# Mixing v with the channel weights in the matmuls that turn it to pixels, and a new order of the steady slot

**Profiler page.** One profiled execution on the slowest core, in us unless ns is written; L12 is line 12 of the kernel. 1 busy time (PEld: TensorE's weight loads), 2 busy tenths in 40 slices (PEclk: granted clock), 3 DMA queues, 4 the chain that ended last, 5 costly groups with the idle time before them and its releaser, 6 DMA issues.

```text
span 1173.6 us, 59489 instructions; the slowest of 8 cores (1169.2 to 1173.6 us)
## 1 busy us (share of the span) xinstructions
PE 1098.7 (94%) x22534; PEld 724.2 (62%) x22534; DVE 919.9 (78%) x3022; ACT 897.1 (76%) x1812; POOL 423.7 (36%) x521
## 2 busy tenths in 40 slices
PE   1899999999999999999999999999999999999975
PEld 0566666666666666666666666666666666666652
DVE  5378877878888887888888778888888888888784
ACT  2358787888778878887888877887888788788866
POOL 2133333333433434333343433343433334343331
PEclk9999999999999999999999989999999999999976
DMA  5132232232233223223322322322322332322210
GB/s 154 41 84 52 74 74 59 71 78 64 66 75 72 62 74 78 61 68 76 75 56 75 76 62 64 71 61 75 78 55 74 76 75 57 76 69 51 59 46 28
DMA packets 127163, 80.39 MB, mean 68 GB/s; under 512 B 87265, under 2 KB 110017, under 8 KB 126785
## 3 DMA queue, kind: packets, MB, share of 16 engines
q1 hardware_dynamic: 125746, 75.63, 26.6%
q10 hardware_dynamic: 1136, 0.96, 0.3%
HBM read 27.29 MB, written 12.58 MB: 34 GB/s over the span
## 4 chain that ended last, share of the span: by engine, by line
PE 84%; ACT 6%; issue 5%; SPq 2%; DVE 2%; DMA 1%; ACTq 0%; POOLq 0%; POOL 0%; DVEq 0%
PE conv_ps L1107 18%; PE conv_ps L1108 17%; PE conv_ps L1110 6%; PE conv_ps L1131 6%; PE wide_ps L1153 6%; PE wide_ps L1171 5%; PE turn_ps L1138 5%; PE wide_ps L1231 4%; ACT p_sp L415 4%; PE wide_ps L1277 3%; PE turn_ps L1185 3%; PE conv_ps L1208 2%; PE conv_ps L1144 2%; PE conv_ps L1138 2%; PE conv_ps L1219 2%
## 5 line engine op out<-in xcount | busy, mean ns | idle before, releaser
L1107 PE MATMUL conv_ps<-xa,conv_a 128*128 128x448 f16 (+2 forms) x1152 | 399.6, 347 | 1.4 <-DVE xb L675 1.4
L1108 PE MATMUL conv_ps<-xb,conv_b 128*128 128x448 f16 (+2 forms) x1152 | 398.6, 346 | 0.0
L1050 POOL TENSOR_TENSOR p_sp<-p_sp,rel_exp 128x512 f32<-128x512 f32 x192 | 238.7, 1269 | 238.4 <-ACT p_sp L415 238.4
L1039 POOL TENSOR_SCALAR xn<-xp,ln_r,ln_nb 128x96 f32<-128x96 f32 x256 | 107.6, 435 | 345.9 <-DVE ln_nb L669 345.9
L1107 PEld LDWEIGHTS conv_ps<-xa,conv_a 128*128 128x128 f16 x1152 | 112.4, 98 | 94.7 <-issue 3.6
L1108 PEld LDWEIGHTS conv_ps<-xb,conv_b 128*128 128x128 f16 x1152 | 113.0, 98 | 86.5 <-issue 1.5
L1059 POOL TENSOR_TENSOR o_sb<-x,fb 96x512 f32<-96x512 f32 x62 | 71.6, 1155 | 156.2 <-DVE fb L909 156.2
L374 ACT ACTIVATE xn<-x_pix,ln_nb,ln_r 128x96 fp8e5<-128x96 f32 x244 | 94.0, 455 | 42.9 <-DVE ln_nb L669 42.9
L477 ACT ACTIVATE hq<-hb 128x1536 fp8e5<-128x1536 f16 x63 | 93.4, 1483 | 35.3 <-DVE hb L849 35.3
L855 DVE TENSOR_REDUCE z_sp<-p_sp 128x24 f32<-128x1536 f32 x63 | 110.4, 1753 | 2.5 <-POOL p_sp L1050 1.3
L849 DVE TENSOR_SCALAR hb<-h,b_f 128x512 f16<-128x512 f16 x189 | 60.2, 371 | 58.0 <-ACT h L460 58.0
(11 more groups left out here) (151 smaller groups left out, 2341.1 us busy)
## 6 DMA issues: line engine op xcount, KB each, us to landing
xp<-x_pix SPq DMA_DIRECT2D x64, 192.0 KB, 3.7
kx<-kn SPq DMA_DIRECT2D x384, 32.0 KB, 2.0
xc<-x_chan SPq DMA_DIRECT2D x64, 192.0 KB, 2.8
out<-o_sb SPq DMA_DIRECT2D x64, 192.0 KB, 2.6
v_sb<-qv_sb SPq DMA_DIRECT2D x64, 64.0 KB, 2.3
v_sb<-v_sb SPq DMA_DIRECT2D x256, 16.0 KB, 2.2
v_sb<-kv_sb SPq DMA_DIRECT2D x64, 64.0 KB, 3.0
xr<-xa SPq DMA_DIRECT2D x128, 28.0 KB, 1.9
```

Source lines behind the costliest of these rows:

```text
L1039: nc.gpsimd.tensor_scalar(xn[0][:, j, :], xp[:, u % XB, j, :], ln_r[:, 0, j:j + 1], ln_nb[:, 0, j:j + 1], ALU.mult, ALU.add).then_inc(done ...
L1050: nc.gpsimd.tensor_tensor(weights, weights, table.unsqueeze(1).to_broadcast([128, NW // 2, 2 * NP]), ALU.mult).then_inc(done["pb"], 1)
L1107: mm(dst, conv_a[:, dy + 1, cols(dx)], shifted(xa), start=(k == 0), stop=False)
L1108: mm(dst, conv_b[:, dy + 1, cols(dx)], shifted(xb), start=False, stop=False)
```

**Starting point.**

| what | value |
|---|---|
| median of 3 runs | 1178.69 us (1177.08 to 1179.32) |
| the profiled execution | 1175.17 us, its span 1173.6 us on the slowest core |
| spans of the 8 cores, granted clock | 1169.2 to 1173.6 us, 0.979 to 0.984 |
| busy: PE, DVE, ACT, POOL | 1098.7 (94%), 919.9 (78%), 897.1 (76%), 423.7 us (36%) |
| PE busy from 120 to 1060 us | 920.27 of 940.00 us |
| chain that ended last | PE 84%, ACT 6%, issue 5%, SPq 2%, DVE 2% |
| one steady slot (first matmul of the third conv tile at 600.70, the next at 617.81) | 17.11 us |
| DVE, mean ns of one: sum of the spatial weights L855, sum of squares L681, second heads L902, hidden bias L849 (3 a slot) | 1753, 662, 746, 371 |
| ACT, mean ns of one: hidden sums L460, spatial exp L415 (3 a slot), normalise L374 (4 a slot) | 1451, 598, 455 |

**Task.**

```python
q, k, v = qkv(layernorm(x))            # 1x1 conv, then depthwise 3x3, on windows of 8x8 pixels
q, k = q / norm(q * scale), k / norm(k)                   # per channel, over the 64 pixels
attn_ch = einsum('bhcn,bhdn->bhcd', q, k) * temperature   # 16x16 per head
attn_sp = einsum('bhcn,bhcm->bhnm', q, k) + bias          # 64x64 per head
out = einsum('bhcd,bhdn->bhcn', softmax(attn_ch), v)
out = einsum('bhcn,bhnm->bhcm', out, softmax(attn_sp))
x = x + proj(out) + proj_b
x = x + ffn(layernorm(x))              # 96 -> 384 -> 96, 8 bit factors, 16 bit sums
```

**Change tried.** In the steady slots v is no longer turned by transposes. `mix_v` (unit m, at the start of the slot) multiplies v, as the stationary side, with the transposed channel weights, so its output is already turned and mixed; it lands in `wide_ps`. `divide_v` divides that by the spatial sums, `weigh_v` multiplies by the spatial weights, and `project` reads the result in one matmul, as `weigh_channels` and `attended` are out of the slot. The channel weights are finished one slot sooner (unit s in place of m), the spatial sums, their inverse and the division one slot later (unit m in place of s). The order of the slot's steps changes on ScalarE, VectorE and PE: the hidden layer is issued behind the first taps of conv tile 1, the layer norm's last steps are spread over the start of the next slot. The last three units keep the former way under the names `late_...`.

```diff
@@ -517,10 +522,10 @@
                     square(n, 1, "ksq", "kss")
                 if live(c):
                     evacuate_v2(c)
+                if live(n):
+                    guess_norms(n)
                 if live(g):
                     normalise(g)
-                if live(n):
-                    guess_norms(n)
                 if live(f):
                     network_sums(f, wide_ps[:, 2, :])
                 if live(m):
@@ -536,29 +541,28 @@
                     for dy in range(3):
                         act.dma_start(conv_r[3 * E + 3 + dy:3 * E + 4 + dy, :], fold_lo[C:KA, dy, :])\
                            .then_inc(s_bias, 16)
+                if live(s):
+                    channel_exp(s)
                 if live(c):
                     after(act, "cva", c)
                     evacuate(c, 0, qv_sb, "qv")
                     square(c, 0, "qsq", "qss")
-                if live(m):
-                    attended(m)
                 if live(s):
                     spatial_exps(s)
-                    channel_exp(s)
                 if live(n):
                     turned_q(n, turn_ps[:, 0, :])
                     turned_k(n, turn_ps[:, 1, :])
+                if live(m):
+                    attended_pixels(m)
                 if live(g):
                     hidden_sums(g)
-                if live(m):
-                    attended_pixels(m)
                 if b == 1:
                     act.wait_ge(s_shift, 3)
                     nc.scalar.activation(rel_exp[:, :, :], rel_shift[:, :, :], ACT.Exp).then_inc(s_rel16, 1)
+                if b > 0 and (live(b) or live(m)):
+                    guess(b)
                 if live(g):
                     hidden_bits(g)
-                if b > 0 and (live(b) or live(m)):
-                    guess(b)
             e, d, c, b, a = LAST
             late_squares(a)
             spatial_exps(b)
...
+            def divide_v(s):
+
+                after(dve, "rz_sp", s)
+                after(dve, "mvps", s)
+                after(dve, "ups", s - 1)
+                nc.vector.tensor_tensor(
+                    vn[:, :, :, :].rearrange("p r w (a d) -> p r (w a) d", d=HD),
+                    wide_ps[:, :, 0:NW // 2 * PC].rearrange("p r (h d) -> p r h d", d=HD),
+                    rz_sp[:, :, :, :].rearrange("p r w a -> p r (w a)").unsqueeze(3)
+                    .to_broadcast([128, PAIRS, NW, HD]), ALU.mult).then_inc(done["vn"], 1)
...
@@ -918,16 +935,37 @@
 
             for t in SLOTS:
                 b, a, c, n, s, m, g, f = units(t)
+                both = b > 0 and (live(b) or live(m))
+                if live(m):
+                    spatial_sums(m)
+                if b > 1 and (live(b - 1) or live(m - 1)):
+                    refine(b - 1, 0)
+                if live(m):
+                    spatial_inverse(m)
+                if b > 1 and (live(b - 1) or live(m - 1)):
+                    refine(b - 1, 1)
+                if live(m):
+                    divide_v(m)
+                if b > 1 and (live(b - 1) or live(m - 1)):
+                    refine(b - 1, 2)
                 if live(n):
                     sum_squares(n, 1, "ksq", "kss")
+                if b > 1 and (live(b - 1) or live(m - 1)):
+                    refine(b - 1, 3)
+                if live(n):
                     clamp_squares(n)
-                if live(m):
-                    channel_weights(m)
-                    turn_weights(m)
+                if live(b):
+                    dve.wait_ge(s_xp[b % XB], 16 * (b // XB + 1))
+                    batch_sums(1, lambda j: xp[:, b % XB, j, :])
                 if live(n):
                     refine_norms(n, 0)
+                if live(b):
+                    means(1, b)
+                if live(n):
                     refine_norms(n, 1)
                     refine_norms(n, 2)
+                if live(n):
+                    norm_q(n)
                 if live(f):
                     network_bias(f)
                 if live(m):
@@ -936,43 +974,39 @@
                     scale_scores(s)
                     channel_max(s)
                 if live(n):
-                    norm_q(n)
+                    norm_k(n)
                 if live(s):
                     shift_scores(s)
-                if live(n):
-                    norm_k(n)
                 if live(a):
                     lower_input(a)
-                if live(b):
-                    dve.wait_ge(s_xp[b % XB], 16 * (b // XB + 1))
-                    statistics(1, b, lambda j: xp[:, b % XB, j, :])
-                if live(c):
-                    sum_squares(c, 0, "qsq", "qss")
+                if live(s):
+                    channel_sums(s)
                 if live(m):
                     add_input(m)
                 if live(s):
-                    channel_sums(s)
                     channel_inverse(s)
+                    channel_weights(s)
+                    turn_weights(s)
+                if live(c):
+                    sum_squares(c, 0, "qsq", "qss")
                 setup_between(b, s)
+                if live(m):
+                    statistics_2(m)
+                if both:
+                    variances(b)
                 if live(g):
                     hidden_bias(g)
-                if live(m):
-                    statistics_2(m)
-                if b > 0 and (live(b) or live(m)):
-                    variances(b)
-                if live(s):
-                    spatial_sums(s)
-                if b > 0 and (live(b) or live(m)):
-                    for step in range(4):
-                        refine(b, step)
-                if live(s):
-                    spatial_inverse(s)
-                    divide_v(s)
...
+            def mix_v(m):
+
+                after(pe, "aT_ch", m)
+                gathered(pe, m)
+                after(pe, "f16", m - 3)
+                after_latest(pe, ("h16", m - 2), ("p_sp", m, PAIRS))
+                for i in range(NW // 2):
+                    for h in range(2):
+                        w = 2 * i + h
+                        for r in range(PAIRS):
+                            ch = slice(r * PC, (r + 1) * PC)
+                            last = mm(wide_ps[h * NP:(h + 1) * NP, r, i * PC:(i + 1) * PC],
+                                      v_sb[ch, m % 2, w * NP:(w + 1) * NP], aT_ch[ch, m % 2, h * NW // 2 + i, :],
+                                      start=True, stop=True)
+                last.then_inc(done["mvps"], 1)
+
             def weigh_v(m):
 
-                after_latest(pe, ("h16", m - 2), ("p_sp", m, PAIRS))
-                weigh_late_v(m)
-
-            def weigh_late_v(m, pair=wide_ps):
+                after(pe, "vn", m)
+                for w in range(NW // 2):
+                    for r in range(PAIRS):
+                        for h in range(2):
+                            px = slice(h * NP, (h + 1) * NP)
+                            last = mm(wide_ps[r * PC:(r + 1) * PC, h, w * 2 * NP:(w + 1) * 2 * NP],
+                                      vn[px, r, w, :],
+                                      p_sp[px, m % 2, r, w, :, :].rearrange("p a n -> p (a n)"),
+                                      start=True, stop=True)
+                last.then_inc(done["ups"], 1)
...
+            def project(m):
+
+                after(pe, "u1", m)
+                after(pe, "v2", m + 3)
+                after(pe, "x2q", m - 1)
+                mm(conv_ps[2][0:C, :].rearrange("p (i h n) -> p i h n", h=2, n=NP), projT,
+                   u_sb[:, :].rearrange("p (h i n) -> p i h n", h=2, n=NP),
+                   start=True, stop=True).then_inc(done["yps"], 1)
...
@@ -1309,9 +1372,13 @@
                     pe.wait_ge(s_thirds[c % 2], 16 * THIRDS * (c // 2 + 1))
                     after(pe, "xs2", g)
                     conv2(c)
+                if live(m):
+                    mix_v(m)
+                if live(c):
                     after(pe, "qsq", n)
                     conv(c, 0, 0, 4)
                 if live(f):
+                    after(pe, "vn", m)
                     output_layer(f, wide_ps[:, 2, :])
                 if live(m):
                     weigh_v(m)
@@ -1328,7 +1395,7 @@
                 if live(c):
                     conv(c, 0, 9, 11)
                 if live(m):
-                    weigh_channels(m)
+                    project(m)
                 if live(s):
                     after(pe, "f16", f)
                     after(pe, "u1", m)
@@ -1336,18 +1403,16 @@
                 if live(n):
                     turn_qk(n)
                 if live(m):
-                    project(m)
+                    turn_attended(m)
                 if live(a):
                     after(pe, "xh_lo", a)
+                if live(c):
+                    conv(c, 1, 0, 2)
                 if live(g):
                     hidden_layer(g)
                 if live(c):
-                    conv(c, 1, 0, 2)
-                if live(m):
-                    turn_attended(m)
```

(122 more changed lines are left out.)

**Outcome.** Run time went down by 2.9%.

The changed kernel takes 1141.77 us (median of 4 runs, 1141.44 to 1145.35) against 1178.53 us (4 runs, 1177.08 to 1179.32) before: a ratio of 0.9705, 95% interval 0.9688 to 0.9722, and 36.8 us less between the medians. The profiled execution took 1141.44 us, its span 1139.9 us.

What follows compares the result with a forecast made beforehand. The prediction took TensorE to bound the kernel: 0.85 us off a 17.11 us slot gives 16.26, a ring takes some back to 16.45; 0.66 us over 61 slots is 40 us, 1178.7 to about 1138 us, range 1118 to 1164.

Steps and rivals of the forecast that it cites:

- TensorE bounds the slot: Whole steady slot: TensorE, busy 920 of 940 us, sets the time, so its groups' start-to-start cost counts.
- `weigh_channels` and the transposes of v leave: TensorE's list: the mixing by `weigh_channels`, 0.86 us a slot, and four transposes of v, 0.34 us, both go.
- `mix_v` costs 0.65 us, by the channel scores: New TensorE group: 24 small products, as many and as wide as the channel scores at 0.63 us, put at 0.65.
- A wait of 0.3 us in front of the hidden layer goes: TensorE between `project` and hidden layer: some 0.3 us waiting for the last spatial exponential should go.
- "no change" for `project`: `project` on TensorE: streams the same 512 columns in one product instead of two, so its cost stays.
- A ring through three engines gives some 0.2 us back: Beside TensorE's list: hidden bias through normalise to hidden sums, 16.1 to 16.5 us; slot becomes 16.45 us, not 16.26.
- ScalarE's relief counted in with the rest: ScalarE: losing the two copies of `attended` is named beside the 0.3 us hidden-layer wait, with no size of its own.
- The new place of the hidden layer only takes a wait away: Hidden layer issued behind the first taps of tile 1: helps remove some 0.3 us of waiting; no other effect priced.
- The way to the other side, a ring of 17.4 us by ScalarE: ScalarE: waits behind `channel_exp` and the norms' guess stretch the ring, kernel about 1196 us; slower by over 0.2%: chance 0.10.
- The sum: Whole kernel: 0.66 us less a slot over 61 slots, 40 us, fill and drain unchanged, giving about 1138 us.

**Why the prediction was right on the time, and which steps of it failed.**

The prediction said 1138 us (1118 to 1164); the kernel takes 1141.8 us. The main cause of the 36.8 us is that each of some 58 steady slots is shorter by 0.64 us, 17.27 us before and 16.63 us after. In the typical slot this is made of three parts: TensorE's own work is 0.41 us less (0.87 and 0.33 us of matmuls gone, 0.81 us new, small shifts beside them), its wait of 0.29 us in front of the hidden layer is gone, and 0.08 us came in as a wait for the layer norm. Shown by runs: with 0.32 us of transposes added to TensorE in each slot the changed kernel took 1157.1 us, 15.4 us more; with two copies given back to ScalarE it took 1173.7 us; with the hidden layer in its old place 1192.3 us. So less work on TensorE, a lighter list of ScalarE and the new order are all needed. That the time came out within 4 us is partly luck, as two misses of the prediction cancel: `mix_v` cost 0.16 us more than it said, and the ring took back 0.08 us a slot, not 0.2.

- **TensorE bounds the slot.** Right in the main, 0.24 of 0.32 us of added work showed. But after the change its own work is 16.40 us of the typical slot, and a ring through VectorE and ScalarE (steps that each wait for the one before, from one slot's division of v to the next one's) takes 16.49: the two bound the slot together. With 0.14 us taken off TensorE's list the typical slot stayed at 16.47 us; 0.7 us more on ScalarE cost 0.52 us a slot on average.
- **`weigh_channels` and the transposes of v leave, 0.86 and 0.34 us.** Right: 0.87 and 0.33 us on average, both gone.
- **`mix_v` costs 0.65 us, by the channel scores.** The mis-sized term: its products take 0.65 us, but four waits stand in front of them, and another 0.16 us went there, 0.81 us in all. With the waits put ahead of the conv tile the gap was gone (1.26 to 1.12 us). The Trainium skill, Perfetto Trace Analysis, section Identifying Dependency Chains, says that waits on several engines may be instructions of their own in front of the one that needs them; the run agrees, as the gap went with them. The rival was the change of product shape, from 128x32 to 32x64. The Trainium skill, TensorEngine Tiling (Array Packing), section Tiling Modes, says that a change of tiling mode drains the engine. The trace fits it: without the waits `mix_v` starts 0.14 us after the last product of the conv tile, where products of one shape inside these groups start 0.01 us apart; but the conv taps that stood behind the same tile before the change started 0.14 us after it too, so the new shape is not what the 0.16 us went to.
- **A wait of 0.3 us in front of the hidden layer goes.** Right. `project` and what stands behind it fell from 1.17 to 0.95 us, and `project` itself had only 0.88 us of this: that is what is left of the 1.17 when the hidden layer alone is moved in the kernel before. In its new place and form it takes 0.95 us with no wait, and the taps in front of it 0.60 in place of 0.69, so "no change" for `project` with its surroundings holds to 0.02 us.
- **A ring through three engines gives some 0.2 us back.** The length was right, 16.1 to 16.5 us by the prediction and 16.49 us from one division to the next; what it gives back was put too high, 0.08 us in the typical slot (channel scores with the wait behind them 0.63 to 0.71 us), and half of its way was wrong. From hidden bias over the spatial sums, the division, the squares' sum and the guess to normalise it runs as the prediction said. But from there the prediction led it over TensorE to the hidden layer and the hidden sums, where VectorE has 0.1 us of slack. The tight way goes on through ScalarE and VectorE: the copies of the network's sums and the attended values, channel scores and exponentials, q's copy and squares, spatial exponentials, x1 in pixels, statistics. With 0.61 us of copies put on that way the typical slot grew from 16.49 to 17.09 us, and the division still waited for the spatial sums in every slot. Halving the spatial sums left the kernel at 1141.8 us, as the division then waits 0.9 us for `mix_v`; so the sums alone do not set the slot, and the ring around them is not disproved by it.
- **ScalarE's relief counted in with the rest.** Too little was made of it. The sum treats the two copies as a side gain; as they lay on the ring, they decide whether the rest can be had. With two such copies back and TensorE's list still short, the kernel took 1173.7 us: 6.9 us are left of the gain, against 1180.7 us for the kernel before on the same chip.
- **The new place of the hidden layer only takes a wait away.** Also too simple. In the kernel before, that move alone cost 30.2 us (1208.7 us): the wait in front of the hidden layer went, 0.29 us, and one of 0.80 us came in front of the product with v, whose division stood behind VectorE's spatial sums and refining steps. In the changed kernel the old place costs 50.5 us, as TensorE then waits 0.8 us for the spatial exponentials in each slot. Order and work belong together: neither part can be priced by itself.
- **The way to the other side, a ring of 17.4 us by ScalarE.** It did not come, but was the right rival: one pair of copies more brings the slot to 17.15 us.
- **The sum.** 61 slots of 0.66 us, 40 us, against 36.8 measured. The prediction took a typical slot for before (17.11 us) and a loaded one for after (16.45); the averages are 17.27 and 16.63 us, each with a few longer slots, and the difference is nearly the same.

**What to carry to other kernels.**

When the first engine has no idle time left, work taken off it is only worth what the rings through the other engines allow: read at each hand-over how far ahead the supplier is, less the shortest distance that the hand-over ever shows (0.33 less 0.25 us here), before crediting a saving of 0.64 us, and count what the change takes off the supplier too. Making one step shorter does not show that the ring through it has room, when a second supplier arrives 0.2 us sooner; loading the ring, or shortening the list beside it, does. Price a group of small matmuls from start to start with the waits in front of it. A step moved in a fixed-order slot has to be followed to everything behind its result; the same move cost 30 us in one order and was worth 50 us in the other.

**What the runs showed of the hardware.**

Small matmuls in different parts of the array follow each other fast: the 24 products of the channel scores, 48 matmul instructions of 64x32 by 32 columns, start within 0.63 us, 13 ns each. The Trainium skill, TensorE: Matmul & The Clock Gate, Part 1, states that start-to-start never drops below about 25 ns. For these packed products the measurement decides: 13 ns, so that figure is not to be used for them.

Between groups of different shape the distance is larger: from the last product of the third conv tile (102x32) to the first full-size tap (128x128) 0.14 us in the kernel before, and to the first 32x64 product 0.14 us with no wait between them; with four wait instructions between them, whose semaphores had been given over 1 us before, 0.28 us.

TensorE can stop for 0.5 to 1.9 us while no semaphore holds it. With the four waits moved ahead of the conv tile, 52 of 56 pauses over 0.5 us began within 0.1 us before to 1 us behind the landing of a 16 KB instruction packet, 41 of the 56 inside the small products of `mix_v`, and they made 8.0 us a core, against 1.2 us in the changed kernel, 10 of 10 behind such a packet. The 6.8 us between them are nearly all of the 7.2 us by which moving the waits made the kernel slower. That the loading is the cause is the reading that fits; no run varied it.

The clock fell once in the middle of the kernel before, on the profiled core. These are stretches of it, busy time by engine, with the granted clock after POOL:

```profile
680.00:690.00 10.00, 9.86 (x134) 5.66 (x132) 7.22 (x25) 8.13 (x16) 4.64 (x6) 1.00 0.41 97
...
697.00:702.00 5.00, 4.54 (x17) 2.98 (x18) 1.92 (x9) 2.51 (x6) 3.72 (x3) 0.58 0.28 50
```

A granted clock of 0.58 means 1.2 GHz for most of the stretch, right after a pause of 0.96 us inside the spatial scores; that slot took 21.69 us in place of 17.11. Steady parts stand at 2.4 GHz before and after the change.
